# Token tiles loaded between weight loads, and the first query blocks taken two by two

### What does this kernel compute?

```python
def bitlinear(x, W):                       # ternary weights, 8-bit rows
    sw = mean(abs(W)) + 1e-5
    Wq = clip(round(W / sw), -1, 1) * sw
    sx = 127 / clip(max(abs(x), axis=-1, keepdims=True), 1e-5, None)
    xq = clip(round(x * sx), -128, 127) / sx
    return einsum('bsd,od->bso', xq, Wq)

xn = layernorm(x)                          # x: (4, 4096, 2048) f32
q, k, v = (bitlinear(xn, W) for W in (Wq, Wk, Wv))   # 16 query, 4 key/value heads of 128
q, k = rope(q), rope(k)
p = softmax(causal(q @ k.T / sqrt(128)))   # 4 query heads share a key/value head
attn = bitlinear(p @ v, Wo)
ffn = ((silu(xn @ gate.T * gs) * (xn @ up.T * us)) @ down.T) * ds   # inner width 5632
out = x + attn + ffn
```

### What was edited?

In the projections, the four token tiles of the next chunk are loaded after the second, the fourth and (two of them) the fifth of the last eight weight loads. The transposes move: in a chunk of 24 groups the eight turns follow groups 15 to 22 (counted from 0) instead of 16 to 23, in a chunk of eight two follow group 0, and one each of groups 1 to 6. In the attention, blocks 3 and 0 are taken together, one unit of each in turn, and then blocks 2 and 1; from block 4 on the order is as before. For this there are four query buffers instead of two, three context buffers instead of two, two diagonal tiles instead of one, and an output weight ring of six buffers instead of eight. The quantization and transposes of blocks 0 and 1 come three pairs later after their last pair, and the output projection of the first four blocks starts 17 instead of 14 pairs after the last of their pairs.

```diff
+        def turn(pos, ng):
+            first = max(0, ng - 9)
+            at = [first + max(0, k - (ng == 8)) for k in range(8)]
+            return [k for k in range(8) if at[k] == pos]
...
                     for c in range(8):
-                        for k in range(24 if c < 4 else 8):
+                        ng = 24 if c < 4 else 8
+                        for k in range(ng):
                             n = base[c] + k
                             if n >= 8:
                                 e.wait_ge(s_mm, pend[n - 8])
...
-                        if c + 1 < 8:
-                            xq_loads(c + 1)
+                            if c + 1 < 8:
+                                for j, at in enumerate((1, 3, 4, 4)):
+                                    if k == ng - 8 + at:
+                                        xq_load(4 * (c + 1) + j)
...
-                            if pos >= ng - 8:
-                                transposes(8 * (c + 1) + pos - (ng - 8))
+                            for T in turn(pos, ng):
+                                transposes(8 * (c + 1) + T)
...
-    pairs = [(i, kv, t) for i in range(NB) for kv in range(NKV) for t in range(i + 1)]
+    order = [3, 0, 2, 1] + list(range(4, NB))
+    units = [(i, kv) for two in ((3, 0), (2, 1)) for kv in range(NKV) for i in two]
+    units += [(i, kv) for i in range(4, NB) for kv in range(NKV)]
+    pos_of = {i: n for n, i in enumerate(order)}
+    unit_no = {u: n for n, u in enumerate(units)}
+    pairs = [(i, kv, t) for i, kv in units for t in range(i + 1)]
...
-        at = blk_last[i] + TR_LAG
+        at = blk_last[i] + TR_LAG + 3 * (i in (0, 1))
...
-        lo = blk_last[4 * c + 3] + OP_LAG
+        lo = max(blk_last[4 * c:4 * c + 4]) + OP_LAG + 3 * (c == 0)
...
-            ring = [sb(f"a_ring{i}", [128, 16, 128], BF16, st) for i in range(8)]
+            ring = [sb(f"a_ring{i}", [128, 16, 128], BF16, st) for i in range(6)]
...
-                    q_load(0)
-                    q_load(1)
+                    for p in range(4):
+                        q_load(p)
...
-                            if n == blk_last[i] + 3:
+                            late = 3 * (i in (0, 1))
+                            if n == blk_last[i] + 3 + late:
                                 quant(i, 0)
-                            if n == blk_last[i] + 5:
+                            if n == blk_last[i] + 5 + late:
                                 quant(i, 1)
```

More of the change, by code:

```diff
@@ L662, in _, with xq_load @@
                 def _(e):
[L663 to L668, removed]
+                    def xq_load(tl):
+                        if tl >= 4:
+                            e.wait_ge(s_tr, 2 * (tl - 3))
+                        e.dma_start(out=xqt[tl % 4][:], in_=xq_scr[tl]).then_inc(s_xq[tl % 4], 16)
                     def q_store(c):
@@ L674, in q_store @@
                                     ).then_inc(s_qs[c % 2], 16)
-                    xq_loads(0)
+                    for tl in range(4):
+                        xq_load(tl)
                     for c in range(8):
-                        for k in range(24 if c < 4 else 8):
+                        ng = 24 if c < 4 else 8
+                        for k in range(ng):
                             n = base[c] + k
@@ L681, in _ @@
                                 e.wait_ge(s_mm, pend[n - 8])
-                            tl = k if k < 8 else k
                             e.dma_start(out=ring[n % 8][:].rearrange("p a b -> p (a b)"),
-                                        in_=tern[tl]).then_inc(s_w[n % 8], 16)
-                        if c + 1 < 8:
-                            xq_loads(c + 1)
+                                        in_=tern[k]).then_inc(s_w[n % 8], 16)
+                            if c + 1 < 8:
+                                for j, at in enumerate((1, 3, 4, 4)):
+                                    if k == ng - 8 + at:
+                                        xq_load(4 * (c + 1) + j)
                         if 1 <= c <= 4:
@@ L773, in _ @@
                                          AF.Identity, scale=stokv[:, tl:tl + 1]).then_inc(s_va, 1)
-                        if c + 1 < 8 and pos >= ng - 8:
-                            evac(8 * (c + 1) + pos - (ng - 8))
+                        if c + 1 < 8:
+                            for T in turn(pos, ng):
+                                evac(8 * (c + 1) + T)
                 @block.vector
@@ L860, in build_program @@
     tail = []
-    for i in range(NB):
-        at = blk_last[i] + TR_LAG
+    for i in order:
+        at = blk_last[i] + TR_LAG + 3 * (i in (0, 1))
         if at + 2 < NP + 2:
@@ L894, in phase_attn @@
         st = ExitStack()
-        s_q = [sem("a_q0"), sem("a_q1")]
+        s_q = [sem(f"a_q{i}") for i in range(4)]
         s_sc, s_exp, s_msk, s_pv0, s_use = (sem("a_sc"), sem("a_exp"), sem("a_msk"), sem("a_pv0"),
@@ L900, in phase_attn @@
         s_me = [sem("a_me0"), sem("a_me1")]
-        s_w = [sem(f"a_w{i}") for i in range(8)]
+        s_w = [sem(f"a_w{i}") for i in range(6)]
         s_r = [sem(f"a_r{i}") for i in range(4)]
@@ L905, in phase_attn @@
         with st:
-            qb = [sb(f"a_q{i}", [128, NH * 128], BF16, st) for i in range(2)]
+            qb = [sb(f"a_q{i}", [128, NH * 128], BF16, st) for i in range(4)]
             pp = [sb(f"a_pp{i}", [128, 1024], BF16, st) for i in range(4)]
@@ L909, in phase_attn @@
             rs = sb("a_rs", [128, 4], F32, st)
-            ctx = [sb(f"a_ctx{i}", [128, D], F32, st) for i in range(2)]
-            mx = sb("a_mx", [128, 8], F32, st)
+            ctx = [sb(f"a_ctx{i}", [128, D], F32, st) for i in range(3)]
+            mx = sb("a_mx", [128, 12], F32, st)
             rsx = sb("a_rsx", [128, 4], F32, st)
@@ L914, in phase_attn @@
             cqT = [sb(f"a_cqT{i}", [128, NDT, 512], BF16, st) for i in range(2)]
-            dg = sb("a_dg", [128, 128], F32, st)
+            dg = [sb(f"a_dg{i}", [128, 128], F32, st) for i in range(2)]
             bcs = [sb(f"a_bcs{i}", [128, 512], F32, st) for i in range(2)]
-            ring = [sb(f"a_ring{i}", [128, 16, 128], BF16, st) for i in range(8)]
+            ring = [sb(f"a_ring{i}", [128, 16, 128], BF16, st) for i in range(6)]
             res = [sb(f"a_res{i}", [128, 512], F32, st) for i in range(4)]
@@ L926, in wo_load @@
                     def wo_load(k):
[L927 to L930, removed]
+                        if k >= 6:
+                            e.wait_ge(s_og, k - 5)
+                        e.dma_start(out=ring[k % 6][:].rearrange("p a b -> p (a b)"),
+                                    in_=tern[24 + k % 16]).then_inc(s_w[k % 6], 16)
                     def res_load(k):
@@ L943, in store @@
                                     ).then_inc(s_o[k % 4], 16)
-                    for k in range(8):
+                    for k in range(6):
                         wo_load(k)
@@ L949, in _ @@
                     for k in range(64):
-                        if k + 8 < 64:
-                            wo_load(k + 8)
+                        if k + 6 < 64:
+                            wo_load(k + 6)
                         store(k)
@@ L967, in beside @@
                         if kind == "tr":
-                            t.wait_ge(s_cq, c + 1)
+                            t.wait_ge(s_cq, pos_of[c] + 1)
                             pt = pm[b][:].bitcast(BF16)
@@ L971, in beside @@
                                 mm = t.transpose(pt[:, j * 128:(j + 1) * 128],
-                                                 cq[c % 2][:, (k * 8 + j) * 128:(k * 8 + j + 1) * 128],
+                                                 cq[pos_of[c] % 2][:, (k * 8 + j) * 128:(k * 8 + j + 1) * 128],
                                                  ident_bf[:])
@@ L975, in beside @@
                         elif kind == "bc":
-                            t.wait_ge(s_dg, c + 1)
-                            t.matmul(pm[b][:, 0:128], ones, dg[:], start=True,
+                            t.wait_ge(s_dg, pos_of[c] + 1)
+                            t.matmul(pm[b][:, 0:128], ones, dg[pos_of[c] % 2][:], start=True,
                                      stop=True).then_inc(s_mp[b], 1)
@@ L982, in beside @@
                             if dt == 0:
-                                t.wait_ge(s_w[n % 8], 16 * (n // 8 + 1))
+                                t.wait_ge(s_w[n % 6], 16 * (n // 6 + 1))
                                 if h == 0:
-                                    for u in [("tr", 4 * c + 3, 0), ("tr", 4 * c + 3, 1)]:
+                                    for u in [("tr", order[4 * c + 3], 0), ("tr", order[4 * c + 3], 1)]:
                                         t.wait_ge(s_me[bank_of[u]], ord_of[u] + 1)
-                            mm = t.matmul(pm[b][:], ring[n % 8][:, dt, :], cqT[c % 2][:, dt, :],
+                            mm = t.matmul(pm[b][:], ring[n % 6][:, dt, :], cqT[c % 2][:, dt, :],
```

(47 more changed lines are left out.)

### Where does the old version spend its time?

One profiled execution on the slowest core, in us unless ns is written; L12 is line 12 of the kernel. 1 busy time (PEld: TensorE's weight loads), 2 busy tenths in 40 slices (PEclk: granted clock), 3 DMA queues, 4 the chain that ended last, 5 costly groups with the idle time before them and its releaser, 6 DMA issues. The chain is left out here.

```text
span 3206.9 us, 47261 instructions; the slowest of 8 cores (3186.6 to 3206.9 us)
## 1 busy us (share of the span) xinstructions
PE 3063.9 (96%) x17686; PEld 1557.5 (49%) x18034; DVE 1166.1 (36%) x1739; ACT 1039.3 (32%) x1019; POOL 404.6 (13%) x445
## 2 busy tenths in 40 slices
PE   6999999999999999999999989999886999999998
PEld 3444444444444444444444444444443656666664
DVE  4222222245112236666211124444336644333222
ACT  4101101022112224444211011100224767888880
POOL 0000000011111110000111102222210011110002
PEclk9999999999999999999999989999998999999999
DMA  8876776679998888888899745554632233332226
GB/s 204 166 153 152 156 155 148 150 158 204 206 222 187 192 194 192 186 196 188 200 209 214 156 136 179 189 197 159 241 125 99 79 119 96 97 95 61 66 62 184
DMA packets 133515, 510.89 MB, mean 159 GB/s; under 512 B 15152, under 2 KB 15536, under 8 KB 117936
## 3 DMA queue, kind: packets, MB, share of 16 engines
q1 hardware_dynamic: 90672, 356.84, 34.6%
q0 software_dynamic: 40320, 142.62, 28.5%
q10 hardware_dynamic: 2304, 8.39, 0.8%
HBM read 566.52 MB, written 79.69 MB: 202 GB/s over the span
## 5 line engine op out<-in xcount | busy, mean ns | idle before, releaser
L323 PE MATMUL f_pg<-xnT,f_ring 128*128 128x512 bf16 x2756 | 634.0, 380 | 6.9 <-ACT xnT L385 3.8
L333 PE MATMUL f_pu<-xnT,f_ring 128*128 128x512 bf16 x2761 | 632.5, 379 | 2.9
L1051 ACT ACTIVATE a_pp<-a_psc 128x1024 bf16<-128x1024 f32 x544 | 554.4, 1024 | 153.6 <-PE a_psc L1026 127.0
L323 PEld LDWEIGHTS f_pg<-xnT,f_ring 128*128 128x128 bf16 x2816 | 275.8, 98 | 336.4 <-issue 6.9
L333 PEld LDWEIGHTS f_pu<-xnT,f_ring 128*128 128x128 bf16 x2816 | 275.5, 98 | 332.2 <-issue 0.2
L490 DVE SCALAR_TENSOR_TENSOR hdnT<-f_pu,c_us,f_sg 128x512 bf16<-128x512 f32 x176 | 132.1, 751 | 737.7 <-PE f_pu L333 731.3
L395 ACT ACTIVATE f_sg<-f_pg,c_gs 128x512 bf16<-128x512 f32 x176 | 121.0, 687 | 795.2 <-PE f_pg L323 794.9
L1006 PEld LDWEIGHTS a_pv<-vaug,a_pp 128*128 128x128 bf16 x4352 | 292.7, 99 | 157.6 <-issue 47.6
L1006 PE MATMUL a_pv<-vaug,a_pp 128*128 128x129 bf16 x4352 | 342.9, 222 | 22.9 <-DVE a_pp L1152 17.1
L740 PE MATMUL k_pg<-k_xqT,k_ring 128*128 128x512 bf16 x1497 | 346.0, 386 | 13.2 <-ACT k_xqT L756 10.8
L1026 PE MATMUL a_psc<-a_q,kT 128*128 128x512 bf16 x978 | 305.6, 386 | 15.2 <-DMA a_q<-q_scr 7.0
(11 more groups left out here) (83 smaller groups left out, 1917.3 us busy)
## 6 DMA issues: line engine op xcount, KB each, us to landing
f_ring<-gu_w POOLq DMA_DIRECT2D x176, 512.0 KB, 7.6
f_xw<-at_w SPq DMA_DIRECT2D x80, 1024.0 KB, 7.8
k_ring<-tern SPq DMA_DIRECT2D x128, 512.0 KB, 4.6
f_xw<-x_perm SPq DMA_DIRECT2D x32, 1024.0 KB, 6.5
f_ring<-dn_w POOLq DMA_DIRECT2D x64, 512.0 KB, 9.5
a_ring<-tern SPq DMA_DIRECT2D x64, 512.0 KB, 3.8
tern<-f_xqb SPq DMA_DIRECT2D x40, 512.0 KB, 9.2
f_xT<-xT_own SPq DMA_DIRECT2D x32, 512.0 KB, 8.2
```

What stands on the lines that cost most here:

```text
L323: mm = t.matmul(pg[E % 2][:], wt[:, dt, :], xnT[:, dt, tc * 512:(tc + 1) * 512], start=(dt == 0), stop=(dt == NDT - 1))
L333: mm = t.matmul(pu[E % 2][:], wt[:, dt, :], xnT[:, dt, tc * 512:(tc + 1) * 512], start=(dt == 0), stop=(dt == NDT - 1))
L1051: a.activation(pp[n % 4][:], psc[n % 2][:], AF.Exp).then_inc(s_exp, 1)
```

### How long did it take before?

| | |
|---|---|
| time before, median of 3 runs | 3229.84 us (3209.5 to 3600.08) |
| profiled execution: its time, span of the slowest core | 3208.55 us, 3206.9 us |
| TensorE matmul (PE) busy | 3063.9 us, 96% |
| VectorE (DVE), ScalarE (ACT), GpSimd (POOL) busy | 1166.1, 1039.3, 404.6 us |
| PE idle before transposes, until a token tile's load landed | 34.1 us |
| PE idle before projection groups, until ScalarE had copied to xqT | 10.8 us |
| PE idle before value matmuls, until VectorE had masked | 17.1 us |

### What did the forecast say?

TensorE was taken to set the end nearly everywhere, VectorE the limit in the first four query blocks. 43 us from the projections and about 10 from the attention gave 3209 - 53 = 3156 us, between 3138 and 3186.

### Did it help?

The edit saved 1.5% of the run time.

The changed kernel takes 3167.33 us (median of 4 runs, 3167.01 to 3738.93); the kernel before took 3221.03 us (median of 4, 3209.5 to 3600.08). The ratio is 0.9848, with a 95% interval of 0.9805 to 0.9892: about 1.5% faster. The comparison leaves out executions in which the cores of one die ran at a lower clock. The profiled execution took 3167.01 us, with a span of 3165.4 us, 41.5 us less than before.

A forecast was written before the change was run, and what follows sets the result against it.

The forecast's parts named there:

- 43 us from the projections: Projection stage: loads started several groups ahead and transposes ended a group before the next chunk win back nearly all of about 46 us.
- 10 us from the attention: First four query blocks, limited by VectorE: interleaving evens its work out, 64 to 66 us where 79 passed, about 10 us gained.
- losses at the seven chunk boundaries: Projections: TensorE's waits for token tile and ScalarE's copy, and work at a lower clock, add up to about 46 us.
- The lower clock: Projections: after the 3.99 us load wait, the first transposes and the group behind them run slow, counted in the chunk losses.
- 64 to 66 us after the start: First four query blocks: 50 us for sixteen units, 10 for two quantizations and 4 of start, where 79 us passed.
- two blocks' quantization falls into block 4: Attention, block four: it then carries two quantizations, which gives 2 to 4 us back.
- the start in its new order: Start of the attention: 4 us counted within the 64 to 66 us for the first four query blocks.
- The other side: Long units collide with short ones' masks, and ring loads behind tile waits come late, some 8 us per eight-group chunk; about 3212 us.
- the smaller ring: Output projection: a ring of six instead of eight buffers should cost nothing.

### Why was the prediction right, and where it was not?

The forecast was 3156 us, between 3138 and 3186, most likely within 2%; measured were 3167 us and a ratio of 0.9848. The direction was right, and the time lay within the range: 41.5 us were gained in the profiled executions where 53 were forecast. The sum was made of two gains, 43 us from the projections and 10 us from the attention; the first came in full, and the second had the wrong sign, which more than accounts for the 11 us by which the forecast was too low.

**The main cause: TensorE no longer stands still between the chunks of the projections.** The stage took 520.0 us on the slowest core before and takes 473.3 us now. The prediction counted the losses at the seven chunk boundaries as about 46 us (its rows give 45: four of 4.8 and three of 8.5) and took 43 of them; 46.7 are gone on the slowest cores, and 39.7 in the mean of the eight (513.0 to 473.3). With the projections of the changed kernel and the attention of the kernel before, the ratio to the kernel before was 0.9852 (0.9831 to 0.9873): this part alone is the whole gain.

**The early loads carry most of it, and the moved transposes need them.** With the early loads but the transposes at their old places the stage took 485.1 us, 27.9 less than the 513.0 of the kernel before (means over the cores): no wait for a load was left, and the seven waits for ScalarE's copies, 10.9 us in all, were back. Moving the transposes as well brought the other 11.8 us. With the moved transposes but the loads behind all weights the stage took 528.5 us, 15.5 more than in the kernel before, and the kernel 3227.07 us in one run: TensorE asked for the tile one group sooner while the load started no sooner, and waited 46.3 us in seven times. The Trainium skill (DMA: Bandwidth & Descriptors, Queues, rings and completion order) says that each DMA engine consumes a queue's descriptors in ring order; this fits the waits of tiles queued behind weights in that run, though no run here shows the order of descriptors itself.

**The lower clock was rightly counted as part of the loss.** The prediction took the whole length of a chunk against undisturbed groups, and so the matmuls that run slow behind a wait too. In an eight-group chunk before, the granted clock was 0.92 and the transposes behind a 3.99 us wait took 1.01 instead of 0.61 us; in the changed kernel the clock is 1.00 in the chunks. Of the 46.7 us, 34.0 were idle time inside the stage; the other 12.7 were mostly work that ran slow.

**Nothing is left in the stage but work.** 128 groups at 3.45 us, 56 turns of transposes at 0.45 us and 7 table matmuls at 0.86 us make 472.8 us; 473.3 were measured. The Trainium skill (TensorE: Matmul & The Clock Gate, Wait — 56ns, not 53.3ns?) gives 215.7 ns from start to start of full-clock matmuls with 512 columns; 32 of them took 6.91 us here, 215.9 ns each, so the trace agrees.

**The step that failed: that taking the first blocks two by two would gain 10 us.** The prediction said that VectorE limits the first four query blocks and that the new order evens its work out; they would end 64 to 66 us after the start instead of 79. VectorE is indeed the limit for most of that time: with the reduction to a unit's maximum left out, the time from the first scores to the first output matmul fell from 93.6 to 84.4 us. But the baseline was read too late: 79 us after the first scores VectorE was already quantizing the last of these blocks; its last mask had come at 73.8 on that core. By the same event, the mask of the last unit of these blocks, the kernel before took 72.6 us and the changed one 70.7 (means over eight cores), so 2 us were gained there. And that was given back: two blocks' quantization falls into block 4, as the prediction had it (at 2 to 4 us), and by the second mask of block 4 the two kernels are level, at 86.5 and 86.7 us. From the first mask to the first output matmul VectorE is busy 70.08 us before and 71.25 after, in 86.73 and 86.56 us.

**What remains is a loss of 4 us in the attention, and most of it comes late.** The prediction put 4 us down for the start in its new order and did not set against it that the old order began sooner: with the one-pair units of block 0 in front VectorE had its first mask 3.51 us after the first scores, and with block 3 in front it has it after 7.51 us. But that delay is made up before the last mask of these blocks, as said. When the 57th pair's exponential starts, 93.9 us after the first scores against 94.7 before, the changed kernel has done eight matmuls of the output projection less, 1.7 us of work, and so has lost 0.9 us. Another 2.7 us go between the 121st and the 133rd pair: 24.3 to 24.6 us passed there on every core, and 21.6 before. The output projection, which starts 17 instead of 14 pairs after the first four blocks, there waits 2.87 us for a copy of VectorE, which is at a unit's result, and the granted clock falls to 0.93 in the mean of the stretch. With 14 pairs and the order as changed this stretch took 21.6 to 21.7 us again on every core; so the delay, which the prediction gave no price, costs the larger part of the 4 us. That kernel was no faster (3167.64 us): its output projection began in the same pair as the last of the transposes and scale copies it needs, TensorE waited 1.86 and 1.75 us for them on the slowest core, and 4.6 us were lost by the 57th pair (99.3 us after the first scores). No run has the long block in front with both a pair of slack and another place for the groups' ends, so what the order costs by itself stays open; with the delay it is the 0.9 us up to the 57th pair. Taking two blocks in turn brought nothing even with the short one in front and the old delays: the attention from its first scores to the end took 783.5 us, against 782.3 of the kernel before and 786.2 of the changed one (means over the cores).

**The other side did not come.** The prediction named a collision of masks and late ring loads as the way to 3212 us. The wait for the masks fell from 17.1 to 12.7 us, and no wait for weights appears in the projections, although the last two token tiles now go ahead of the last three weight loads. The output projection with its ring of six buffers waits for VectorE 7.5 us instead of 5.5, and not for a load: no wait for the smaller ring shows, as forecast.

### What carries over to other kernels?

Where a busy engine waits for a load at every boundary of a loop, issue the load some steps sooner first: here that alone brought 28 of the 40 us (means over the cores). Then move its use one step ahead of the boundary, so that the copy behind it is hidden: that brought the other 12, and without the earlier load it made the stage 15 us longer than it was. Where another engine limits a stage, evening out its work gains nothing unless its idle time falls. When work that is spread between other work is begun a few steps later, look at every place where its groups now end, not only at its start: three pairs of delay cost 2.7 us some 100 us further on. And compare two orders by the same event in both traces and with the same work done, not by the end of whatever was in flight.

### What was not expected of the hardware?

Behind the wait of 3.99 us before a transpose the granted clock stood at the lower of its two levels (0.50) for another 5.2 us, and the group behind it took 5.82 us for its 16 matmuls instead of 3.62. With the transposes, at 1.01 instead of 0.61 us, this wait cost more than half as much again in slow work. The rows, before:

```profile
2315.68:2320.90 5.22, 5.22 (x19) 2.42 (x20) 0.00 (x0) 1.02 (x1) 0.76 (x1) 0.50 1.02 412
```

```profile
2316.48 5.82 PE L740 MATMUL k_pg<-k_xqT,k_ring 128*128 128x512 bf16 x16
2322.14 0.61 PE L700 MATMUL k_ptr<-ident_bf_s,k_xqt 128*128 128x128 bf16 x8
2322.59 3.62 PE L740 MATMUL k_pg<-k_xqT,k_ring 128*128 128x512 bf16 x15
```

Not every wait had this price: behind two of the seven on this core, of 2.85 and 3.18 us, the clock stayed at 1.00. The waits for the token tiles also differed by core, for a reason that no run shows: the projections took 505.6 to 520.0 us before, and 473.0 to 474.2 us once nothing waited for a load.
